# An LSTM step: the first half's h is multiplied on GpSimd, its cell state lies in PSUM, and its seeds are written later

**Profile.** The page is one execution under the profiler, slowest core; times in us unless marked ns, Lnnn a source line. Parts: engine busy times, 40 slices in busy tenths (PEclk is TensorE's granted clock), DMA queues, the critical chain, the costliest instruction groups (busy, mean ns, idle before and its releaser), DMA issues.

```text
span 480.4 us, 73444 instructions
## 1 busy us (share of the span) xinstructions
PE 468.6 (98%) x33339; PEld 411.7 (86%) x33339; DVE 321.6 (67%) x1734; ACT 345.8 (72%) x2565; POOL 129.4 (27%) x666
## 2 busy tenths in 40 slices
PE   8799999999999999999999999999999999999995
PEld 7688888888888888888888888888888888888884
DVE  1467766677677676776776776667767767676664
ACT  1477777777777777777777777777777777777774
POOL 5022223222222222222222222322222222222221
PEclk9999999999999999999999999999999999999998
DMA  5000011000000000000000000000000000000000
GB/s 201 7 11 12 11 15 16 10 10 12 9 11 10 11 9 11 10 10 9 11 11 10 10 9 10 10 10 11 10 10 9 10 9 8 11 0 10 12 5 15
DMA packets 41183, 7.16 MB, mean 15 GB/s; under 512 B 40125, under 2 KB 40621, under 8 KB 41133
## 3 DMA queue, kind: packets, MB, share of 16 engines
q1 hardware_dynamic: 40612, 5.07, 6.7%
q10 hardware_dynamic: 520, 1.66, 1.0%
HBM read 4.60 MB, written 2.10 MB: 14 GB/s over the span
## 4 chain that ended last, share of the span: by engine, by line
PE 91%; ACT 2%; DVE 2%; issue 1%; DMA 1%; POOL 1%; ACTq 0%; POOLq 0%; DVEq 0%
PE gates_ps L470 69%; PE proj_ps L503 21%; DMA wx<-in_L_cond_Wx_dram 1%; PE gates_ps L534 1%; DVE states_first L389 1%; ACT tanh_first L313 1%; DVE h L397 1%; ACT turn_ps L301 1%; DVE scan_add L385 0%; ACTq L281 0%; PE turn_ps L534 0%; ACT gates_ps L309 0%; POOL xT L266 0%; PE proj_ps L534 0%; ACT gates_ps L305 0%
## 5 line engine op out<-in xcount | busy, mean ns | idle before, releaser
L470 PEld LDWEIGHTS gates_ps<-h,wh 128*32 128x32 f32 x32768 | 323.6, 109 | 48.4 <-DVE h L397 44.3
L470 PE MATMUL gates_ps<-h,wh 128*32 128x32 f32 (+1 forms) x32768 | 352.3, 193 | 4.0 <-issue 1.6
L503 PE MATMUL proj_ps<-xT,wx_piece 128*128 128x128 f32 x512 | 125.0, 326 | 0.6 <-POOL signal L274 0.5
L301 ACT ACTIVATE turn_ps<-gates_ps 128x8 f32<-128x8 f32 x256 | 41.5, 162 | 110.4 <-PE gates_ps L470 110.4
L268 POOL COPY wx_piece<-wx 128x128 f32<-128x128 f32 x256 | 78.1, 305 | 135.1 <-DVE h L397 133.9
L385 DVE TENSOR_TENSOR scan_add<-turn_ps,states_first 128x8 f32<-128x8 f32 x256 | 43.2, 169 | 93.1 <-ACT turn_ps L301 93.1
L294 ACT COPY gates_ps<-xproj 128x48 f32<-128x48 f32 x472 | 96.3, 204 | 0.8 <-DVE h L397 0.2
L251 POOL COPY hist<-h 128x16 f32<-128x16 f32 x244 | 41.7, 202 | 194.0 <-DVE h L397 193.7
L503 PEld LDWEIGHTS proj_ps<-xT,wx_piece 128*128 128x128 f32 x512 | 76.1, 188 | 11.7 <-POOL signal L274 0.9
L389 DVE TENSOR_TENSOR_SCAN turn_ps<-gates_ps,scan_add 128x24 f32<-128x24 f32 x256 | 55.2, 216 | 20.7 <-ACT gates_ps L305 0.3
L389 DVE TENSOR_TENSOR_SCAN states_first<-scan_by_first,scan_add 128x24 f32<-128x24 f32 x256 | 54.7, 214 | 8.7
(11 more groups left out here) (56 smaller groups left out, 90.0 us busy)
## 6 DMA issues: line engine op xcount, KB each, us to landing
rows<-in_x_dram SPq DMA_DIRECT2D x240, 8.0 KB, 1.7
out_dram<-rows SPq DMA_DIRECT2D x240, 8.0 KB
wx<-in_L_cond_Wx_dram ACTq DMA_DIRECT2D x2, 512.0 KB, 5.6
wh<-in_L_cond_Wh_dram ACTq DMA_DIRECT2D x1, 512.0 KB, 6.8
wh<-in_L_cond_Wh_dram SPq DMA_DIRECT2D x1, 512.0 KB, 3.8
rows<-in_x_dram SPq DMA_DIRECT2D x16, 2.0 KB
out_dram<-rows SPq DMA_DIRECT2D x16, 2.0 KB
rows<-in_x_dram SPq DMA_DIRECT2D x16, 6.0 KB
```

Source lines behind the costliest of these rows:

```text
L301: nc.scalar.activation(f_gate[c], preact(t, 2 * c, 1)[:, 0, :], ACT.Sigmoid).then_inc(f_ready[c], 1)
L470: last = nc.tensor.matmul(gates_ps[U * a:U * (a + 1), bank, at:at + N * (z1 - z0)], wh[:, c, col:col + U], h[:, c, z0:z1, :].rearrange("p ...
L503: last = nc.tensor.matmul(proj_ps[:, 0:P], wx_piece[s][:, :], xT[:, :, c, :], start=(c == 0), stop=(c == NC - 1), skip_group_check=True)
```

**Old kernel.**

| | before |
|---|---|
| median of 3 runs | 482.32 us (481.18 to 484.0) |
| the profiled execution: its time, its span | 482.47 us, 480.4 us |
| granted TensorE clock | 0.997 of full |
| busy: PE, DVE, ACT, POOL | 468.6, 321.6, 345.8, 129.4 us |
| POOL instructions | 666 |
| chain that ended last | PE 91%, ACT 2%, DVE 2% |
| sigmoid of o, first half to PSUM / second half to SBUF | 159 / 179 ns |
| sigmoid of f, first half to PSUM / second half to SBUF | 162 / 178 ns |
| f times c, first half (c in SBUF) / second half (c in PSUM) | 169 / 139 ns |
| tanh of c, first half SBUF to SBUF / second half PSUM to PSUM | 213 / 162 ns |

**Computes.**

```python
xW = einsum('ntd,dk->ntk', x, Wx) + b
def step(carry, xw_t):
    prev_h, prev_c = carry
    a = xw_t + prev_h @ Wh
    i = sigmoid(a[:, :H]);  f = sigmoid(a[:, H:2*H])
    o = sigmoid(a[:, 2*H:3*H]);  g = tanh(a[:, 3*H:])
    next_c = f * prev_c + i * g
    next_h = o * tanh(next_c)
    return (next_h, next_c), next_h
...
return x + hs
```

**Change tried.** The first half's f and o go to SBUF instead of PSUM, and its scan's result (i, g triples with c) to PSUM bank 0 instead of SBUF. The second half's scan factors move from bank 1 to bank 3. The first half's h is multiplied by GpSimd instead of VectorE. ScalarE writes the early seeds of the next step behind the sigmoid of o of the first half instead of ahead of that of i and g of the second, and they have a semaphore of their own, which TensorE waits for at the start of a step; the late seeds no longer wait for the first half's h.

```diff
-        states_first = sb("states_first", [P, 3 * N])
+        f_first = sb("f_first", [P, N])
...
+        o_first = sb("o_first", [P, N])
...
-        by_second = gates_ps[:, 1, PASS:PASS + 3 * N]
+        states_first = gates_ps[:, 0, PASS:PASS + 3 * N]
+        by_second = gates_ps[:, 3, PASS:PASS + 3 * N]
...
-        f_gate = (turn_ps[:, PASS - 2 * N:PASS - N], f_second[:, :])
-        o_gate = (gates_ps[:, 4, PASS:PASS + N], o_second[:, :])
+        f_gate = (f_first[:, :], f_second[:, :])
+        o_gate = (o_first[:, :], o_second[:, :])
...
@@ gpsimd, at the end of each step @@
+                if t >= BODY:
+                    pool.wait_ge(hist_ready, t // BODY)
+                pool.wait_ge(factors_ready[0], t + 1)
+                nc.gpsimd.tensor_tensor(h[:, 0, place(t), :], o_gate[0], tanh_c[0], ALU.mult).then_inc(h_ready[0], 1)
...
@@ scalar @@
                 forget(t, 1)
-                if t + 1 < T:
-                    seed(t + 1, early)
                 enter(t, 1)
                 cell(t, 0)
                 output(t, 0).then_inc(factors_ready[0], 1)
+                if t + 1 < T:
+                    seed(t + 1, early).then_inc(seeded_early, 1)
                 output(t, 1)
                 cell(t, 1).then_inc(factors_ready[1], 1)
                 if t + 1 < T:
-                    act.wait_ge(h_ready[0], t + 2)
                     seed(t + 1, late).then_inc(seeded, 1)
...
@@ vector @@
                 new_c(1)
-                hidden(0)
-                hidden(1)
+                hidden_second()
...
@@ tensor, at the start of a step @@
+                pe.wait_ge(seeded_early, t + (s + 1))
                 pe.wait_ge(h_ready[0], t + (s + 1))
```

More of the change, by code:

```diff
@@ L110, in lstm_residual_kernel @@
         PASS = 512 - 4 * N
-        by_second = gates_ps[:, 1, PASS:PASS + 3 * N]
+        states_first = gates_ps[:, 0, PASS:PASS + 3 * N]
+        by_second = gates_ps[:, 3, PASS:PASS + 3 * N]
         states_second = turn_ps[:, PASS:PASS + 3 * N]
         tanh_c = (tanh_first[:, :], turn_ps[:, PASS - N:PASS])
-        f_gate = (turn_ps[:, PASS - 2 * N:PASS - N], f_second[:, :])
-        o_gate = (gates_ps[:, 4, PASS:PASS + N], o_second[:, :])
+        f_gate = (f_first[:, :], f_second[:, :])
+        o_gate = (o_first[:, :], o_second[:, :])
         scan_by = (scan_by_first[:, :], by_second)
-        states = (states_first[:, :], states_second)
+        states = (states_first, states_second)
         def of_three(tile):
@@ L164, in lstm_residual_kernel @@
         xproj_ready = sem("xproj_ready")
+        seeded_early = sem("seeded_early")
         seeded = sem("seeded")
@@ L316, in _ @@
             act.wait_ge(zeros_set, 1)
-            nc.scalar.activation(f_second[:, :], states_first[:, 0:N], ACT.Sigmoid)
+            nc.scalar.activation(f_second[:, :], scan_by_first[:, 0:N], ACT.Sigmoid)
             act.wait_ge(bias_set, 2)
@@ L327, in _ @@
             act.wait_ge(zeros_set, ZEROS)
-            seed(0, early)
+            seed(0, early).then_inc(seeded_early, 1)
             seed(0, late).then_inc(seeded, 1)
@@ L390, in new_c, with hidden_second @@
                                                  ).then_inc(c_ready[c], 1)
-                def hidden(c):
-                    dve.wait_ge(factors_ready[c], t + 1)
-                    if t % BODY == 0 and t > 0:
+                def hidden_second():
+                    dve.wait_ge(factors_ready[1], t + 1)
+                    if t >= BODY:
                         dve.wait_ge(hist_ready, t // BODY)
-                    nc.vector.tensor_tensor(h[:, c, place(t), :], o_gate[c], tanh_c[c], ALU.mult
-                                            ).then_inc(h_ready[c], 1)
+                    nc.vector.tensor_tensor(h[:, 1, place(t), :], o_gate[1], tanh_c[1], ALU.mult).then_inc(h_ready[1], 1)
                 keep(0)
@@ L403, in step @@
                 new_c(1)
-                hidden(0)
-                hidden(1)
-            nc.vector.memset(states_first[:, :], 0.0).then_inc(zeros_set, 1)
+                hidden_second()
             nc.vector.memset(scan_by_first[:, :], 0.0).then_inc(zeros_set, 1)
@@ L429, in _ @@
             dve.wait_ge(bias_set, 2)
-            dve.wait_ge(zeros_set, ZEROS - 2)
+            dve.wait_ge(zeros_set, ZEROS - 3)
             dve.wait_ge(pads_set, 3)
@@ L435, in _ @@
             dve.wait_ge(xproj_ready, BLOCK)
-            for tile in (by_second, states_second):
+            for tile in (states_first, by_second, states_second):
                 nc.vector.memset(tile, 0.0).then_inc(zeros_set, 1)
```

**Estimate beforehand.** Each step is a closed loop where only the end of the first half's h counts. 0.03 + 0.03 + 0.02 - 0.02 = 0.06 us a step, times 256, makes 15 us on 482.3: 497 us, 80% range 482 to 509 us.

**Effect.** Run time went up by 10.9%.

| | before | changed |
|---|---|---|
| median | 481.75 us (4 runs, 480.93 to 484.0) | 534.88 us (4 runs, 534.39 to 535.13) |
| ratio, 95% interval | | 1.1091, 1.1056 to 1.1126 |
| the profiled execution: its time, its span | 482.47 us, 480.4 us | 534.39 us, 532.4 us |
| granted TensorE clock | 0.997 | 0.999 |
| busy: PE, DVE, ACT, POOL | 468.6, 321.6, 345.8, 129.4 us | 466.7, 283.0, 297.4, 179.9 us |

The loss is 534.88 - 481.75 = 53.1 us, or 0.21 us in each of the 256 steps. TensorE, VectorE and ScalarE are all busy for less time than before, and the clock is the same: the time went into gaps. The timeline of the changed kernel answers to the earlier trace rows; its columns are start, duration, engine, line, operation and, in brackets, the idle time before and its releaser.

The account below looks back on a forecast made before the run.

Parts of the forecast that it names:

- What bounds the kernel: Each of the 256 steps: a closed loop of 1.78 us in which only the end of the first half's h counts.
- That leaving VectorE's queue gains almost nothing: First half's h product: VectorE's scan and the output sigmoid end within 0.05 us, so freeing it from VectorE's order gains little.
- GpSimd's product, 0.20 us against 0.17: First half's h: a GpSimd product of 8 elements, estimated from its copies, takes 0.20 us against 0.17.
- GpSimd starts 0.03 us later than VectorE would: Start of the first half's h product: GpSimd starts 0.07 us after what it waits for, 0.03 us more than VectorE.
- TensorE restarts 0.05 us after h: Start of each step: TensorE restarts some 0.05 us after the first half's h product; the sum has no term for it.
- The early seeds behind o delay the second half's h by 0.1 to 0.2 us, just hidden: Second half's h: delayed 0.1 to 0.2 us, but TensorE wants it only some 0.3 us after its restart.
- The sigmoid of o into SBUF costs 0.02 us, c in PSUM gives back 0.02 at most: First half's gates: output sigmoid 0.02 us longer; shorter product with f and tanh give back 0.02 us at most.
- The sum: Whole step: 0.03 + 0.03 + 0.02 - 0.02 = 0.06 us, times 256 = 15 us slower.
- The rival in the prediction: First half's h: GpSimd product of 0.11 us and earlier output sigmoid save 0.03 us a step, 475 us; chance of faster 0.13.

**Why the prediction missed.**

**The main cause.** Of the 53.1 us that the change cost, 36.5 us come from the order of waits at two instructions of the recurrence. TensorE's first matmul of a step and GpSimd's product each got two semaphore waits with the one that comes last written second. With nothing but the two orders swapped, the changed kernel took 498.42 us instead of 534.88. Some 17.4 us more are GpSimd's own price on that path, and the rest of the change is worth about nothing. The second and third lines take it that TensorE's order costs the same behind either engine:

| part of the change | measured as | us |
|---|---|---|
| TensorE's late wait second | the changed kernel with the product back on VectorE, late wait second against first: 498.72 - 481.00 | 17.7 |
| GpSimd's late wait second | all swapped, less the line above: 534.88 - 498.42 - 17.7 | 18.8 |
| GpSimd instead of VectorE, waits in good order | 498.42 - 481.00 | 17.4 |
| all the rest: c in PSUM, f and o in SBUF, seeds behind o | product on VectorE, waits in good order, against before: 481.00 - 481.96 | -1.0 |
| sum | | 52.9 |

The sum is the loss against the median of the kernel before in the last runs (481.96 us). Measured without that assumption, moving GpSimd's early wait to an earlier instruction brought 16.8 us, so GpSimd's part lies at 17 to 19 us.

**How the order costs.** In the traces the wait that is written second is an instruction of its own on the engine's sequencer. With the late wait second, this instruction (51 ns on TensorE, 17 ns on GpSimd) runs only 0.03 to 0.04 us after the releaser has ended, and the weight load or the product starts 0.08 or 0.11 us after it. With the late wait first, it is the early wait's instruction, and it has run before the late wait is met, 0.11 us or more ahead of the weight load. Why 0.08 to 0.11 us pass between the two instructions no run shows.

**What bounds the kernel.** The prediction said that each step is a closed loop, that only the end of the first half's h counts, and that TensorE's large share of the chain of waits hides this. This held: the stretch from TensorE's restart to the end of the sigmoid of o is 1.53 us in the changed kernel against 1.52 us before, and 0.21 us more between there and the next restart, 256 times, is 54 us.

**That leaving VectorE's queue gains almost nothing.** This held as far as the rows go. Before, the scan that the product stood behind ended within 0.05 us of the sigmoid of o that the product needs, and VectorE started the product 0.03 us after that sigmoid (median), sooner than GpSimd did in any run.

**GpSimd's product, 0.20 us against 0.17.** The trace shows 203 ns against 167 ns, as estimated from the copies. The Trainium skill, GPSIMD Engine Reference, section 4.1, calls GpSimd about 2 times slower than VectorE for elementwise operations with two inputs; at 8 elements the two durations here stand at 203 / 167 = 1.2, so that factor does not carry over to this size. The Trainium skill, Perfetto Trace Analysis, section on the per-instruction lifecycle, calls a GpSimd span in the profile unreliable and advises to go by the spacing of the starts of consecutive instructions. The nearest to that here is the spacing from the product's start to TensorE's weight load: 0.25 us behind GpSimd and 0.22 us behind VectorE, each with the late wait first, which agrees with the durations.

**GpSimd starts 0.03 us later than VectorE would: the step that failed.** The estimate came from a GpSimd copy that has one wait and starts 0.06 us after its releaser (the prediction read 0.07). With one wait, or the late wait first, GpSimd's product does start 0.08 us after the sigmoid of o (0.07 in the chain of waits), 0.05 us later than VectorE. But it was built with two waits and the late one second, and started 0.14 to 0.15 us after it, 0.11 us later than VectorE. The trace of the kernel before had a sign of it. These lines of its timeline (start, duration) show an h of the second half, ending at 250.41, and the copy of h that follows three waits in a row, for the second half's h, the first half's and the second half's again:

```profile
250.25 0.16 DVE L397 TENSOR_TENSOR h<-o_second,turn_ps 128x8 f32<-128x8 f32 x1
...
250.57 0.34 POOL L251 COPY hist<-h 128x16 f32<-128x16 f32 x2 [1.62 <-DVE h L397]
```

It starts 0.16 us after its releaser, and there too a sequencer instruction of its own for a wait (43 ns) stands between the two, while the weight copy behind a single wait needs 0.06. The prediction took the cheap one of two GpSimd handoffs that lay side by side.

**TensorE restarts 0.05 us after h: the other half of the same miss.** The prediction carried this handoff over unchanged and said of the seeds only that they move. It looked for their cost in the time of the copies and never at the second wait that the change puts at TensorE's first matmul. In the changed kernel the weight load starts 0.12 us after the product and the first matmul 0.15 us; with the two waits swapped both are 0.05 again.

**The early seeds behind o delay the second half's h by 0.1 to 0.2 us, just hidden.** That it is hidden held, the size did not. From the end of the first half's sigmoid of o to the end of the second half's h 0.46 us pass in the changed kernel against 0.44 before: the seeds push the second half's sigmoid of o back, but its tanh, which comes next, starts as soon after the first half's sigmoid as before (0.09 against 0.08 us). In the changed kernel that h is ready when TensorE restarts, and TensorE first runs 16 tiles on the first half's h. With the seeds in their new place, VectorE multiplying and the late wait first, it ends 0.21 us after the restart, against 0.19 before, TensorE's first load for it comes 0.01 us later than before, and the kernel as a whole lost nothing (481.00 us).

**The sigmoid of o into SBUF costs 0.02 us, c in PSUM gives back 0.02 at most.** The two nearly cancel, as predicted. The sigmoid took 171 ns against 159, and with the late waits first it starts 1.34 us after TensorE's weight load, against 1.36 before. The tanh was the shorter one (178 ns against 213); the product with f, from which the prediction wanted 0.03 us, did not (168 ns against 169).

**The sum.** The prediction's 15 us is close to what GpSimd itself costs with the waits in good order (17.4 us). Some luck is in that. GpSimd's start was 0.05 us later and not 0.03, which with 0.03 us for the product makes 0.08 us a step or some 21 us; on the other side, the kernel with the product on VectorE waited 0.01 us a step for the second half's h, and the one with the product on GpSimd did not. The range ended at 509 us, and the two order terms, 36.5 us together, stood in neither the sum nor the range.

**The rival in the prediction,** that a short product and an earlier o make it faster, would have needed a product of 0.11 us; it is 0.20. The Trainium skill, GPSIMD Engine Reference, section 2.1, describes a small dispatcher in software that runs on GpSimd's cores ahead of each instruction. That GpSimd starts 0.08 us after its releaser, and VectorE 0.03, agrees with it in direction, though no run here separates the dispatch from the rest.

Not tried was the other order on VectorE, where the kernel before has two waits in every second step with the late one first, and no gap.

**What to carry to other kernels.**

In a recurrence, count waits as instructions: where an instruction on the loop waits for two semaphores, write the one that comes last first, or move the early one to an earlier instruction of the same engine (the order was tried on TensorE and GpSimd, the move on GpSimd). Take a handoff's price from a row with the same engine and the same number and order of waits, not from the neatest row. And before blaming the releaser that a profile names, see whether it had ended before: with two waits it may name the wrong one.

**What the runs showed of the hardware.**

- Two waits with the late one second cost 17.7 us in 256 steps, 0.07 us each, at a TensorE matmul, and 17 to 19 us, also 0.07 us each, at a GpSimd product. With the late one first the second wait is nearly free: on TensorE the restart takes 0.05 us and on GpSimd the start 0.08 us, as with one wait.
- Of two waits the one written second was an instruction of its own on the sequencer, 51 ns on TensorE and 17 ns on GpSimd, and the weight load or product behind it started 0.08 or 0.11 us after its start.
- A wait that is met early is not free where it is written ahead of the late one: moving GpSimd's to an earlier instruction brought 16.8 us.
- TensorE's handoff did not depend on who releases it: with one wait it restarts 0.05 us behind GpSimd as behind VectorE.
- The tanh of 8 columns took 178 ns from PSUM to SBUF and 213 ns from SBUF to SBUF, and with the late waits first the sigmoid of o started 0.02 us earlier in the step (1.34 against 1.36 us after the weight load); the whole rest of the change, this included, brought 1.0 us.
